# Two opening stages of a two-layer kernel merged into one, with small bias tables and 32-column tiles

## The edit

The two opening stages become one, `prepare`. In place of a 128 x 512 table of each head, 16 of them, it makes four tables of 16 x 512 (near and far side, plain and mirrored, the constant far value already taken off by the host's one-hot matrices) and writes those. The bands of 128 x 384 per head are made from them by four DRAM-to-DRAM transfers that ScalarE issues at the start of `first_layer`. The step rows of the keys are made in `project_qkv` by GpSimd. Scores and conditioning put four groups of 32 columns side by side on TensorE, and the ratio is computed with 4 x 32 partitions of 512 columns in place of 48 partitions of 2048. Some of the weights' low parts go from VectorE to GpSimd. The gates are stored as rows of 1024 and broadcast when they are loaded.

The diff, cut to its core (tile and semaphore declarations, the deleted bodies of the first stage and the lines moved unchanged are left out):

```diff
+        COLS = {0: 1, 1: 0, 3: 3, 4: 2}
+        cols_at = {0: small, 1: few, 3: ring[:, 0, :]}
+        ROWS = {2: 0, 5: 1}
 
         @block.sync
         def _(sp):
+            def load_x(b):
+                for k in range(KD):
+                    sp.dma_start(xk[:, k, :], g["x_t"][b, k * P:(k + 1) * P, :]).then_inc(x_in[k], 16)
+            def load_piece(n):
+                if n - NS >= NV:
+                    sp.wait_ge(lo_pool, n - NS - NV + 1 + START)
+                elif n >= NS:
+                    sp.wait_ge(lo_done, n - NS + 1 + START)
+                sp.dma_start(staged(n), PIECES[n][0]).then_inc(stage_in[n % NS], 16)
+
+            def load_ada(k):
+                if k >= 2:
+                    sp.wait_ge(ada_mm, k - 1 + START)
+                sp.dma_start(ada_in_sb[:, k % 2, 0:6 * D], g["w_ada"][k * P:(k + 1) * P, :]).then_inc(ada_in[k % 2], 16)
+
+            sp.dma_start(table[:, :], g["rel_table"]).then_inc(table_in, 16)
+            sp.dma_start(shifted[:, :, :], g["shifted"]).then_inc(table_in, 16)
+            sp.dma_start(w_att[:, :, :], g["w_att"].rearrange("(k p) h -> p k h", p=P)).then_inc(small_in, 16)
+            load_x(0)
             sp.dma_start(cond[:, :, :], g["cond_t"].rearrange("(k p) b -> p k b", p=P)).then_inc(cond_in, 16)
+            for n in range(NV):
+                load_piece(n)
+            sp.dma_start(temp[:, :], g["temp"]).then_inc(small_in, 16)
+            sp.dma_start(counts[:, :], g["counts"]).then_inc(small_in, 16)
+            sp.wait_ge(att_mm, 1 + START)
+            load_x(1)
+            for n in range(NV, NP):
+                load_piece(n)
+            sp.wait_ge(bias_copied, 1 + START)
+            for i in range(4):
+                sp.dma_start(g["bias_rows"][i], bias_sb[32 * i:32 * i + H1, :]).then_inc(bias_out, 16)
+            sp.wait_ge(att_mm, 2 + START)
+            for k in range(KD):
+                load_ada(k)
+            sp.wait_ge(r_step, 10 + START)
+            for c in range(NCH):
+                sp.dma_start(g["ratio"].rearrange("(b c) h s -> c h b s", c=NCH)[c], ratio[32 * c:32 * c + H0, :, :]
+                             ).then_inc(ratio_out, 16)
+            sp.wait_ge(mod_done, 2 + START)
+            for j, i in ROWS.items():
+                q = j % 4
+                sp.dma_start(g["gates"][i:i + 1, :].rearrange("o (b n) -> (o b) n", b=B), mod[32 * q:32 * q + B, j // 4, :]
+                             ).then_inc(gate_out, 16)
+            sp.wait_ge(bias_out, 64 + START)
+            sp.wait_ge(ratio_out, 16 * NCH + START)
+            sp.wait_ge(gate_out, 32 + START)
...
         @block.tensor
         def _(pe):
+            def scores(b):
+                for k in range(KD):
+                    pe.wait_ge(x_in[k], 16 * (b + 1) + START)
+                    for c in range(NCH):
+                        mm = pe.matmul(score[32 * c:32 * c + 32, b, :], w_att[:, k, :], xk[:, k, c * CH:(c + 1) * CH],
+                                       start=k == 0, stop=k == KD - 1)
+                mm.then_inc(att_mm, 1)
+
+            pe.wait_ge(table_in, 32 + START)
+            for i in range(4):
+                mm = pe.matmul(small[32 * i:32 * i + 32, :], table[:, :], shifted[:, i, :], start=True, stop=True)
+            mm.then_inc(bias_mm, 1)
+            pe.matmul(few[:, 0:H1], shifted[:, 0, 510:511].to_broadcast([NB, P]), table[:, 0:H1],
+                      start=True, stop=True).then_inc(step_mm, 1)
+            pe.wait_ge(small_in, 16 + START)
+            scores(0)
             pe.wait_ge(cond_split, 2 + START)
             pe.wait_ge(lo_done, 1 + START)
+            pe.wait_ge(bias_copied, 1 + START)
             for f in range(KD):
-                    mm = matmul3(pe, ps[:, 0, 2 * f:2 * f + 2], fv_hi[:, k, f * P:(f + 1) * P],
+                    mm = matmul3(pe, small[:, 2 * f:2 * f + 2], fv_hi[:, k, f * P:(f + 1) * P],
                                  fv_lo[:, k, f * P:(f + 1) * P], cond_hi[:, k, :], cond_lo[:, k, :],
                                  k == 0, k == KD - 1)
             mm.then_inc(ff_mm, 1)
@@ -410,26 +245,58 @@
                 if m >= 2:
                     pe.wait_ge(m_lo_done, m - 1 + START)
                 for k in range(KD):
-                    mm = matmul3(pe, ps[:, 1 + m % 2, :], op_hi[:, k, m * P:(m + 1) * P], op_lo[:, k, m * P:(m + 1) * P],
+                    mm = matmul3(pe, ring[:, m % 2, :], op_hi[:, k, m * P:(m + 1) * P], op_lo[:, k, m * P:(m + 1) * P],
                                  fv_hi[:, k, :], fv_lo[:, k, :], k == 0, k == KD - 1)
                 mm.then_inc(m_mm, 1)
+            scores(1)
+            pe.wait_ge(step_done, 4 + START)
+            pe.wait_ge(ident_in, 16 + START)
+            pe.wait_ge(amax_done, 2 + START)
+            pe.transpose(few[0:B, 0:P], amax[:, :], g["ident_sb"][:, :]).then_inc(amax_mm, 1)
+            pe.wait_ge(spread_done, 1 + START)
+            pe.transpose(few[:, P:P + B], spread[:, :, :].rearrange("b c h -> b (c h)"), g["ident_sb"][0:B, 0:B]
+                         ).then_inc(spread_mm, 1)
+            pe.wait_ge(silu_done, 1 + START)
+            for k in range(KD):
+                pe.wait_ge(ada_in[k % 2], 16 * (k // 2 + 1) + START)
+                for j in range(6):
+                    q = j % 4
+                    mm = pe.matmul(ada[32 * q:32 * q + 32, j // 4, :], silu[:, k, :], ada_in_sb[:, k % 2, j * D:(j + 1) * D],
+                                   start=k == 0, stop=k == KD - 1)
+                mm.then_inc(ada_mm, 1)
+            pe.wait_ge(mod_done, 2 + START)
+            pe.wait_ge(ff_done, 1 + START)
+            for j, kind in COLS.items():
+                q = j % 4
+                for f in range(KD):
+                    c = (kind * KD + f) * B
+                    mm = pe.transpose(cols_at[q][:, c:c + B], mod[32 * q:32 * q + B, j // 4, f * P:(f + 1) * P],
+                                      g["ident_sb"][32 * q:32 * q + B, 32 * q:32 * q + B])
+            mm.then_inc(cols_mm, 1)
 
...
+            for n in range(NV + 2, NP):
+                piece(n)
+            for b in range(B):
+                act.wait_ge(r_step, b + 1 + START)
+                act.activation(att[:, b, :], ratio[:, b, :], ACT.Exp).then_inc(e_done, 1)
...
+            dve.tensor_reduce(amax[:, 1:2], score[:, 1, :], AX.X, ALU.max).then_inc(amax_done, 1)
+            dve.wait_ge(amax_mm, 1 + START)
+            dve.tensor_reduce(top[:, :], few[0:B, 0:P].rearrange("b (c h) -> b h c", c=4), AX.X, ALU.max).then_inc(top_done, 1)
+            dve.wait_ge(top_done, 1 + START)
+            dve.tensor_copy(spread[:, :, :], top[:, :].unsqueeze(1).to_broadcast([B, 4, 32])).then_inc(spread_done, 1)
+            dve.wait_ge(spread_mm, 1 + START)
+            dve.tensor_copy(amax_all[:, :], few[:, P:P + B]).then_inc(amax_all_done, 1)
+            dve.wait_ge(amax_all_done, 1 + START)
+            dve.wait_ge(small_in, 48 + START)
+            for b in range(B):
+                dve.tensor_scalar(ratio[:, b, :], score[:, b, :], amax_all[:, b:b + 1], temp[:, :],
+                                  ALU.subtract, ALU.mult).then_inc(r_step, 1)
+            for b in range(B):
+                dve.wait_ge(e_done, b + 1 + START)
+                dve.tensor_tensor(den[:, b, :], att[:, b, :], counts[:, :], ALU.mult).then_inc(r_step, 1)
+            for b in range(B):
+                dve.wait_ge(r_step, 3 + b + START)
+                dve.tensor_scalar(den[:, b, :], den[:, b, :], EPS_ATT, None, ALU.add).then_inc(r_step, 1)
+            for b in range(B):
+                dve.wait_ge(r_step, 5 + b + START)
+                dve.reciprocal(ratio[:, b, :], den[:, b, :]).then_inc(r_step, 1)
+            for b in range(B):
+                dve.wait_ge(r_step, 7 + b + START)
+                dve.tensor_tensor(ratio[:, b, :], att[:, b, :], ratio[:, b, :], ALU.mult).then_inc(r_step, 1)
+            dve.wait_ge(ada_mm, KD + START)
+            dve.tensor_tensor(mod[:, 0, :], ada[:, 0, :], ada_bias[:, 0, :], ALU.add).then_inc(mod_done, 1)
+            dve.tensor_tensor(mod[0:64, 1, :], ada[0:64, 1, :], ada_bias[0:64, 1, :], ALU.add).then_inc(mod_done, 1)
+            dve.wait_ge(cols_mm, 1 + START)
+            for j, kind in COLS.items():
+                c = kind * KD * B
+                dve.tensor_scalar(g["mod_cols"][:, kind, :, :], cols_at[j % 4][:, c:c + KD * B].rearrange("p (f b) -> p f b", b=B),
+                                  1.0 if kind % 2 == 0 else 0.0, None, ALU.add).then_inc(cols_done, 1)
+
+        @block.gpsimd
+        def _(pool):
+            for n in range(NV, NP):
+                pool.wait_ge(hi_done, n + 1 + START)
+                pool.tensor_tensor(PIECES[n][2], staged(n), f32(PIECES[n][1]), ALU.subtract).then_inc(lo_pool, 1)
 
...
+            skewed = lambda i, lo, hi: bass.AP(g["bias_rows"].tensor, i * H1 * 512 + P - 1 + lo,
+                                               [[512, H1], [-1, P], [1, hi - lo]])
```

(153 more changed lines are left out.)

288 lines of the change are left out of this document (16 added, 272 removed).

## The program it belongs to

```python
# layer 0
att = inputs @ attention_weights                      # 16 heads
att = jnp.exp((att - jnp.max(att, axis=1, keepdims=True)) * temperature)
denom = att * counts + 1e-30                          # att / denom is the kernel's "ratio"
attn_out = (att[..., None] * cumv / denom[..., None]).reshape(..., FINAL)
op = attn_out @ operator + vector[:, None, :]
res = relu(concatenate([inputs, op]) @ ff1 + ff1_bias) # then ff2, residual, layer norm
# layer 1
mod = silu(c) @ w_ada + b_ada                         # 6 x 512 per batch: shifts, scales, two gates
h = _ln(x) * (1.0 + sc_msa) + sh_msa
scores = q @ k.T / sqrt(32) + rel_table[bucket(k - q)] # bucket is constant from 128 away
x = x + g_msa * (softmax(scores) @ v @ w_out + b_out)
x = x + g_mlp * (gelu((_ln(x) * (1.0 + sc_mlp) + sh_mlp) @ w_mlp1 + b_mlp1) @ w_mlp2 + b_mlp2)
```

## Baseline

| | before |
|---|---|
| median time of 3 runs | 4225.34 us (4222.24 to 4230.46) |
| span of the profiled execution | 4226.0 us |
| last vector instruction of the second stage | at 203.62 us |
| first vector instruction of `first_layer` | at 207.74 us |
| PE busy | 3824.0 us (90%) |
| DVE busy | 2408.5 us (57%) |
| POOL busy | 1951.7 us (46%) |
| HBM read, written | 215.56 MB, 109.05 MB |

### One profiled run, no edit

One profiled execution on the slowest core, in us unless ns is written; L12 is line 12 of the kernel. 1 busy time (PEld: TensorE's weight loads), 2 busy tenths in 40 slices (PEclk: granted clock), 3 DMA queues, 4 the chain that ended last, 5 costly groups with the idle time before them and its releaser, 6 DMA issues. The chain is left out here.

```text
span 4226.0 us, 62615 instructions
## 1 busy us (share of the span) xinstructions
PE 3824.0 (90%) x17892; PEld 2270.9 (54%) x17892; DVE 2408.5 (57%) x4651; ACT 1562.4 (37%) x2665; POOL 1951.7 (46%) x964
## 2 busy tenths in 40 slices
PE   6689989779969999999999999999998459999998
PEld 2567777557744443444444444444442347888887
DVE  3343544434368877777778777787871663222222
ACT  1211111122204655556556555666667112112111
POOL 0034343333303665666656665666667453333333
PEclk8799999889968999999999999999999689999999
DMA  6523132144452220222221222222100961100000
GB/s 234 176 80 98 62 109 69 60 155 161 153 147 53 56 54 15 57 57 59 57 57 25 43 59 57 57 59 44 24 9 13 290 209 51 50 30 30 30 30 30
DMA packets 186271, 328.45 MB, mean 78 GB/s; under 512 B 54879, under 2 KB 69375, under 8 KB 177695
## 3 DMA queue, kind: packets, MB, share of 16 engines
q1 hardware_dynamic: 185997, 325.20, 26.9%
HBM read 215.56 MB, written 109.05 MB: 77 GB/s over the span
## 5 line engine op out<-in xcount | busy, mean ns | idle before, releaser
L1350 POOL TENSOR_TENSOR probs<-probs 128x1024 f32<-128x1024 f32 x512 | 1221.1, 2385 | 875.2 <-ACT probs L1251 875.2
L1251 ACT ACTIVATE probs<-ps 128x512 f32<-128x512 f32 x2048 | 1127.2, 598 | 775.1 <-PE ps L1172 461.4
L1288 DVE TENSOR_REDUCE mx<-ps 128x1 f32<-128x512 f32 x1344 | 885.5, 684 | 184.3 <-PE ps L1166 184.3
L1172 PE MATMUL ps<-q,k 128*128 128x512 f32 x2048 | 901.2, 446 | 42.7 <-ACT probs L1251 33.3
L1166 PE MATMUL ps<-k,q 126*128 126x512 f32 x2048 | 849.8, 428 | 52.2 <-DMA v<-v_d 32.0
L1172 PEld LDWEIGHTS ps<-q,k 128*128 128x128 f32 x2048 | 383.6, 189 | 815.6 <-ACT probs L1251 679.9
L1284 DVE CUSTOM_DVE_ANT_0 trash<-ps,wide 128x512 f32<-128x512 f32 x704 | 474.1, 686 | 157.6 <-PE ps L1166 129.6
L1182 PE MATMUL ps<-probs,v 128*32 128x512 f32 x4096 | 548.9, 608 | 6.0 <-ACT cx L1235 5.6
L1166 PEld LDWEIGHTS ps<-k,q 126*128 126x128 f32 x2048 | 405.3, 198 | 151.0 <-DVE mx L1284 47.6
L1309 DVE TENSOR_TENSOR ps<-ps,wt 128x256 f32<-128x256 f32 (+2 forms) x704 | 306.4, 439 | 145.3 <-PE ps L1172 136.9
L1858 POOL TENSOR_TENSOR u_lo<-u,u_hi 128x512 fp32r<-128x512 f32 x128 | 176.0, 1377 | 447.4 <-DVE u_hi L1808 447.4
(11 more groups left out here) (212 smaller groups left out, 4991.2 us busy)
## 6 DMA issues: line engine op xcount, KB each, us to landing
rb<-ratio_d SPq DMA_DIRECT2D x128, 128.0 KB, 3.0
q<-q_hi_d SPq DMA_DIRECT2D x32, 512.0 KB, 8.6
k<-k_hi_d SPq DMA_DIRECT2D x32, 512.0 KB, 11.2
ctx_t_d<-cx SPq DMA_DIRECT2D x128, 128.0 KB, 2.3
x<-x_d SPq DMA_DIRECT2D x16, 1024.0 KB, 6.5
xt<-in_x_t SPq DMA_DIRECT2D x8, 1024.0 KB, 8.9
xt<-in_x_chunks SPq DMA_DIRECT2D x8, 1024.0 KB, 7.7
y<-in_x_tiles SPq DMA_DIRECT2D x8, 1024.0 KB, 5.5
```

The source lines that it names most:

```text
L1172: pe.matmul(st(u, t, a), k[:, u, a, kt * P:(kt + 1) * P], q[:, u, a, qc * CH:(qc + 1) * CH], start=True, stop=True).then_inc(st_mm, 1)
L1251: act.activation(pe_ring[:, t % RING, a, :], st(u, t, a), ACT.Exp).then_inc(exp_done, 1)
L1288: dve.tensor_reduce(out, s1(u, e), AX.X, ALU.max).then_inc(unit_max, 1)
L1350: pool.tensor_tensor(pp[:, d % ADDED, :, :], pe_ring[:, 2 * d % RING, :, :], pe_ring[:, (2 * d + 1) % RING, :, :], ALU.add).then_inc(added, 1)
```

## Measured

New time over old: 0.9749, so faster.

The changed kernel took 4121.37 us (median of 4 runs, 4118.14 to 4125.10) beside 4223.85 us of the kernel before (4 runs on the same chip): 102.5 us less. The ratio is 0.9749, 95% interval 0.9736 to 0.9763. The profiled execution has a span of 4118.9 us against 4226.0.

A forecast was written before the change was run, and what follows sets the result against it. The prediction took the opening for a chain at the very start, its first half paced by transfers, so savings come off the end: 4225 - 95 (opening) + 12 (bands and step rows) = 4142 us, predicted as 4143, range 4120 to 4168.

The forecast's parts named there:

- the step rows on GpSimd: Start of `project_qkv`: four step rows at 4.5 us each make 18 us, some 7 of which delay the projection's first chunk.
- transfers set the pace through the whole first half: Opening before the change, first half: transfers set the pace at 324 GB/s, with the DMA engines 93% busy.
- the opening's end at 112 us: Merged opening stage: its terms add up to an end at 112 us against 207.7, so 95 us less.
- First piece of weights split near 30: Merged stage: batch 0's scores wait for 4 MB until 20 us; the first piece of ff1 is split near 30.
- From there to the end of the product of operator and ff1, 36 us: Merged stage, after the first split: 36 us as in the old kernel (167.6 to 203.6), so ending at 66.
- Second scores, 9 us at half clock: Merged stage, after the product: 32 records, 4 us at full clock and 9 at half, ending at 75.
- The tiles' 0.13 us per record: Scores on TensorE: four 32-column tiles overlap, at 0.134 us per record against 0.44 for the 128-column kind.
- Conditioning, 22 us: Merged stage: 6.3 MB of w_ada wait for the second scores, then cost 19 us with 3 to start, ending at 97.
- Sums, transposes and last stores, 15 us by estimate: End of the merged stage, after conditioning: 15 us by estimate, ending at 112.
- The bands: Start of `first_layer`: 6 MB move in small rows while the stage waits for its first x, 5 us by estimate.
- The way to the other side: Opening: tiles don't overlap, clock stays low, end near 190; later stages held up 30 us; 4238 us; slower given 0.02.

## Review

### Why the prediction was right in direction and 20 us short

The forecast was 4143 us, 82 us less; measured were 4121.4, 102.5 us less, near the low end of the range of 4120 to 4168. Of the 20 us between, 9.4 are the opening, 7 the step rows on GpSimd, 2.5 have no shown cause, and the rest is rounding in the forecast's own sum.

**The main cause.** The opening ends at 102.6 us in place of 207.7, and it stands at the very start, so that nearly all of it comes off the end. Undone part by part, in this order, the 105.1 us are: 52.6 from the tables (with the small tables alone the opening ended at 155.2 and the kernel took 4175.5 us), 18.0 from the new form of conditioning and ratio (with these too, but neither tiles nor merge, it ended at 137.2 and the kernel took 4158.4 us), 22.0 from the 32-column tiles (with all but the merge, 115.2 and 4130.0 us), 12.6 from the merge of the two stages (102.6). The shares depend on the order: in the merged stage the tiles were worth 18.6 us. Half is work that left the opening: 16 products of tables, 18 MB of rows and bands, and their transposes. In the kernel before, TensorE made the 16 tables until 39.4 us and only then began the scores, which began at 14.0 with the small tables; later loads of x took turns with stores of step rows, and 19 us of band transposes and stores stood behind everything else. The prediction had transfers set the pace through the whole first half, at 324 GB/s. That rate is of 50 to 100 us alone: from 0 to 50 the DMA engines were busy for 52% and moved 164 GB/s, and the first scores waited for TensorE's tables, not for loads.

**The step that failed: the opening's end at 112 us.** It came at 102.6. Term by term:

- First piece of weights split near 30: it was 27.2. This held.
- From there to the end of the product of operator and ff1, 36 us, carried over from the kernel before: it took 42.8 us (27.2 to 70.1). The second batch of x now loads ahead of the fourth piece of weights, and ScalarE splits that piece ahead of the first product's result. ScalarE's timeline after:

```profile
45.64 1.91 ACT L281 ACTIVATE fx_hi<-stage 128x2048 fp32r<-128x2048 f32 x1 [15.56 <-DMA stage<-in_ff]
47.46 1.07 ACT L294 ACTIVATE m_hi<-ps 128x512 fp32r<-128x512 f32 x2
48.41 1.91 ACT L281 ACTIVATE f_hi<-stage 128x2048 fp32r<-128x2048 f32 x1
54.34 0.60 ACT L294 ACTIVATE m_hi<-ps 128x512 fp32r<-128x512 f32 x1 [4.01 <-PE ps L59]
```

  ScalarE waits 15.6 us for the piece, with the first products finished behind it (the second block ended at 45.1). So TensorE stood for 3.8 us, and then ran at half the granted clock until 54.8, which cost about 2.7 us more. Two other traces of the same opening have the wait, 2.1 and 1.7 us, but not the slow clock; there the product took 39.6 us and 39.0. A duration carried from another order of loads misses such a wait.
- Second scores, 9 us at half clock: 2.3 us from the end of the product to their reduction. TensorE comes to them at full clock from the product (32 records in 3.6 us, partly beside the product's last split). The tiles' 0.13 us per record, read from attention, was right: eight took 1.06 us at best and 1.93 at half clock. Without tiles the 32 took 13.9 us.
- Conditioning, 22 us, paced by 6.3 MB of loads at 324 GB/s: 22.6 us. The size held; the rate was 289 GB/s, since the third and fourth loads waited for buffers that TensorE was still reading.
- Sums, transposes and last stores, 15 us by estimate: 7.7 us (94.9 to 102.6). This was the largest miss in the opening, and the only large term with no row under it. The 16 transposes of 2 rows take 0.66 us together.

Together 9.4 us. That the sum missed by no more is partly luck: the product took 6.8 us more than its term and the second scores 6.7 less. **The second step that failed: 7 us for the step rows on GpSimd.** They cost nothing. The price was wrong, since the row that it was read from is a difference of two tensors, 4.5 us, while a product with one scalar per partition took 1.96 us. And the place was wrong: GpSimd had 29.5 us between its last low part of h and its first of q in the kernel before (862.2 to 891.7), and the rows fill 10 us of such a gap. The delay of the first chunk was guessed where the kernel's timeline could have been read.

**What held.** The bands cost 5.1 us against 5 estimated, for the reason given: when SyncE issued them behind the first loads, `first_layer` took 646.0 us again in place of 651.0. The way to the other side, tiles that don't overlap, was given 78 us of the opening (190 against 112). With the 32 columns held in zero-padded 128-column weights, at 0.43 to 0.50 us a record, the opening ended 18.6 us later and the kernel took 4142.1 us. The sum with the measured terms is 105.1 - 5.1 = 100.0 us less; of the measured 102.5, 2.5 us are left without a cause that was shown. One trace's opening is itself good to some 3 us: the same code ended it at 99.9, 100.0 and 102.6 us.

### What to carry to other kernels

Work in an opening that nothing in the next stage needs is paid in full; moved into a later stage where its engine has a gap, it cost 0 here (step rows) and 5 us (bands). Making the tables small and moving the rest took 52.6 us off the opening together. Read that gap in the timeline before pricing the move. Look at the order on each engine too: with the DMA engines half idle, the first scores waited for 16 tables that they don't use. When a term of a sum has no row under it, as the 15 us of tail here, look for its instructions in the old trace: that term was put at twice its size.

Whoever issues a transfer of many small rows is part of its price: the same four transfers were harmless from an engine with nothing to do and cost 17.5 us more from ScalarE inside a loop that waits for it.

### What the runs showed of the hardware

- Issuing a transfer can hold the engine for more than half of the time that it moves. The four band transfers (6.3 MB, in 8256 packets of their queue) held ScalarE from 102.5 to 131.3 us, and the last, issued from 126.0 on, landed 23.3 us after that; from SyncE they took from 109.1 to 129.0, and the last landed 20.7 us after 123.2. In the changed kernel one took 23 to 27 us from issue to landing. Most issues in these traces take 0.4 to 0.5 us. The Trainium skill, "DMA: Bandwidth & Descriptors", "Issuing engines are not separate DMA queues", says that the time to initiate a transfer is usually small beside the transfer. Here it was not: 28.8 us of issue stand beside some 47 us from the first issue to the last landing, and the measurement decides.
- Four 32-column tiles, with 512 columns moving, ran at 0.13 us per record at full clock and 0.24 at half; 128-column ones at 0.43 to 0.50. That is 3.3 times (13.90 us against 3.64 makes 3.8, with records that overlap at the ends). The Trainium skill, "TensorE: Matmul & The Clock Gate", "Measured speedup vs the span model", has 2.38 times for three column tiles; no run here has three.
- GpSimd's product of 128x2048 with a scalar per partition took 1.96 us, its difference of two tensors of that size 4.5 to 4.6 us, 2.3 times as long.
- VectorE's two products of 128x512 tensors in the ratio took 3.5 us in the three traces in which GpSimd formed a difference of two tensors beside them, and 1.4 us in the three in which it didn't. The ratio was off the path, so this cost nothing here.
- A stop of TensorE of 3.8 us was followed by 6 us at a granted clock of 0.50. Stops of 2.1 and 1.7 us at the same place in the same code left it at 1.00.
